# A graph attention layer: denominator matmuls of two steps issued together, a mask ring of four slots, and a bias matmul over all 128 rows

**Profile.** One profiled execution on the slowest core, in us unless ns is written; L12 is line 12 of the kernel. 1 busy time (PEld: TensorE's weight loads), 2 busy tenths in 40 slices (PEclk: granted clock), 3 DMA queues, 4 the chain that ended last, 5 costly groups with the idle time before them and its releaser, 6 DMA issues.

```text
span 1900.1 us, 32717 instructions
## 1 busy us (share of the span) xinstructions
PE 1770.1 (93%) x10286; PEld 1253.2 (66%) x10286; DVE 1608.9 (85%) x2404; ACT 1305.2 (69%) x1733; POOL 460.2 (24%) x414
## 2 busy tenths in 40 slices
PE   6978779999989998999999998999989998999998
PEld 6865336666666666766666666666666666666677
DVE  7869898989888998889888998889888988889831
ACT  4546567777767777777767776777767776777732
POOL 1120112222212222222222222222212122222222
PEclk9976689999999999999999999999999999999999
DMA  5515656565655555565556555565646555465510
GB/s 210 201 36 205 216 192 200 184 206 178 206 173 188 181 192 185 172 204 188 206 171 206 173 185 176 181 206 178 210 163 216 174 194 170 169 205 186 185 46 22
DMA packets 96151, 339.02 MB, mean 178 GB/s; under 512 B 11747, under 2 KB 12067, under 8 KB 93926
## 3 DMA queue, kind: packets, MB, share of 16 engines
q1 hardware_dynamic: 95974, 336.82, 52.8%
HBM read 319.90 MB, written 16.88 MB: 177 GB/s over the span
## 4 chain that ended last, share of the span: by engine, by line
issue 62%; POOL 15%; PE 14%; DVE 5%; ACT 2%; DMA 1%; POOLq 0%; SPq 0%; ACTq 0%; DVEq 0%; PEldq 0%
POOL m_lo L445 9%; POOL arena L435 5%; PE bank L848 3%; PE bank L949 3%; PE bank L965 3%; DVE arena L714 1%; PE bank L895 1%; DVE arena L702 1%; PE bank L834 1%; PE bank L896 1%; PE bank L903 1%; DMA arena<-in_adj_tiles 1%; DMA arena<-in_fc_wt 1%; ACT mneg L523 0%; ACT mpos L522 0%
## 5 line engine op out<-in xcount | busy, mean ns | idle before, releaser
L522 ACT ACTIVATE mpos<-arena 128x1024 fp32r<-128x1024 bf16 x512 | 542.3, 1059 | 297.1 <-PE bank L903 152.9
L714 DVE SCALAR_TENSOR_TENSOR arena<-arena 128x1024 bf16<-128x1024 int32 x512 | 674.1, 1317 | 29.6 <-DVE arena L750 4.5
L702 DVE TENSOR_SCALAR arena<-arena,negd 128x512 bf16<-128x512 f32 x1024 | 532.5, 562 | 105.5 <-ACT mneg L523 90.8
L523 ACT ACTIVATE mneg<-arena 128x1024 fp32r<-128x1024 bf16 x512 | 535.6, 1046 | 0.0
L895 PE MATMUL bank<-mpos,wpos 128*128 128x512 f32 x1024 | 458.6, 448 | 53.4 <-ACT mneg L523 28.7
L445 POOL TENSOR_TENSOR m_lo<-arena,m_hi 128x256 fp32r<-128x256 f32 x256 | 215.0, 844 | 927.0 <-ACT m_hi L532 927.0
L896 PE MATMUL bank<-mneg,wneg 128*128 128x512 f32 x1024 | 415.4, 406 | 0.0
L895 PEld LDWEIGHTS bank<-mpos,wpos 128*128 128x128 f32 x1024 | 199.5, 195 | 144.1 <-ACT mneg L523 39.9
L530 ACT ACTIVATE arena<-bank,fc_bias 128x256 f32<-128x256 f32 x256 | 118.7, 464 | 189.1 <-PE bank L949 165.2
L965 PE MATMUL bank<-fc_hi,m_hi 128*128 128x512 f32 x512 | 229.2, 448 | 11.6 <-POOL m_lo L445 10.1
L896 PEld LDWEIGHTS bank<-mneg,wneg 128*128 128x128 f32 x1024 | 200.7, 196 | 43.7 <-issue 14.4
(11 more groups left out here) (112 smaller groups left out, 1854.9 us busy)
## 6 DMA issues: line engine op xcount, KB each, us to landing
arena<-in_adj_tiles SPq DMA_DIRECT2D x512, 512.0 KB, 3.4
xin<-in_x SPq DMA_DIRECT2D x16, 1024.0 KB, 4.9
arena<-in_x SPq DMA_DIRECT2D x32, 512.0 KB, 4.5
out<-arena SPq DMA_DIRECT2D x32, 512.0 KB, 4.9
arena<-sac_dram SPq DMA_DIRECT2D x49, 256.0 KB, 6.9
arena<-in_fc_wt SPq DMA_DIRECT2D x2, 2048.0 KB, 9.8
fcw<-in_fc_wt SPq DMA_DIRECT2D x2, 128.0 KB, 2.8
arena<-in_fc_b SPq DMA_DIRECT2D x1, 256.0 KB, 4.4
```

Of the source, the lines that this page charges most:

```text
L522: act.activation(mpos[:, q % RM, :], src, ACT.Relu, scale=2.0).then_inc(masks, 1)
L523: act.activation(mneg[:, q % RM, :], src, ACT.Relu, scale=-2.0).then_inc(masks, 1)
L702: ins = dve.tensor_scalar(sign_ring[:, q % RM, u * BLK:(u + 1) * BLK], s_bc[:, par, :], negd[:, j:j + 1], 0.5, ALU.is_ge, ALU.subtract)
L714: dve.scalar_tensor_tensor(out=sign_ring[:, q % RM, :], in0=adj_ring[:, q % RA, :], scalar=0.0, in1=sign_ring[:, q % RM, :], op0=ALU.is_gt ...
```

**Timings so far.**

| what | value |
|---|---|
| median of 3 runs | 1907.4 us (1902.84 to 1910.76) |
| span of the profiled execution | 1900.1 us |
| TensorE matmul (PE) busy | 1770.1 us, 93% |
| VectorE (DVE) busy | 1608.9 us, 85% |
| ScalarE (ACT) busy | 1305.2 us, 69% |
| GpSimd (POOL) busy | 460.2 us, 24% |
| L903, two groups of 1024 matmuls | 204.4 and 204.5 us busy, 396 ns of one |
| from 300 to 1800 us: PE idle, ended by ACT L522 | 4.1 us in 14 waits |
| from 300 to 1800 us: PE idle, ended by POOL L445 | 9.0 us in 14 waits |
| from 300 to 1800 us: PE idle that waits for nothing shown | 26.9 us in 6 waits |
| from 300 to 1800 us: DVE idle before L702, ended by ACT L523 | 82.5 us in 145 waits |

**Reference program.**

```python
# x: 8192 x 512, adj: 8192 x 8192 int32
h = layernorm(x, ln1_g, ln1_b)
Wh = h @ W                                    # 512 -> 64
e = (Wh @ a[:64, 0])[:, None] + (Wh @ a[64:, 0])[None, :]
e = where(e >= 0, e, 0.2 * e)
att = softmax(where(adj > 0, e, -9e15), axis=1)
x = x + (att @ Wh) @ fc_w.T + fc_b
h2 = layernorm(x, ln2_g, ln2_b)
m = gelu(h2 @ fc1_w.T + fc1_b) @ fc2_w.T + fc2_b   # 512 -> 1024 -> 512
return x + m
```

**Change tried.** The denominator matmuls of an even step are left for the odd step behind it, where those of both steps are issued together, eight in a row. The mask ring gets four slots; the ring of `sign` keeps two, under a name of its own (`RS`). The matmul that puts in the bias of the second layer now reads all 128 rows of its two operands; the rows of `bias3` beyond the third are set to zero once. A DMA scratch is made smaller, which gives room for the masks.

```diff
-RM = 2
+RM = 4
+RS = 2
+DQ = 2
...
-        sign_ring = part(16, 4).bitcast(BF16).rearrange("p (r n) -> p r n", r=RM)
+        sign_ring = part(16, 4).bitcast(BF16).rearrange("p (r n) -> p r n", r=RS)
...
-            act.sem_inc(masks, 2 * RM)
+            act.sem_inc(masks, 2 * RS)
...
-                        src = sign_ring[:, q % RM, :]
+                        src = sign_ring[:, q % RS, :]
                         act.activation(mpos[:, q % RM, :], src, ACT.Relu, scale=2.0).then_inc(masks, 1)
                         act.activation(mneg[:, q % RM, :], src, ACT.Relu, scale=-2.0).then_inc(masks, 1)
...
                     dve.memset(ones3, 1.0).then_inc(bias_chain, 1)
+                    dve.memset(bias3, 0.0).then_inc(bias_chain, 1)
...
-                for c, (m, dw) in enumerate(((mpos, den_pos), (mneg, den_neg))):
-                    for u in range(PAIR):
-                        j = PAIR * q + u
-                        o = 32 * (2 * c + u)
-                        half = m[:, r, u * BLK:(u + 1) * BLK].bitcast(BF16)[:, 1::2]
-                        ins = pe.matmul(ps_den[o:o + 3, :], dw[:, j, :], half, start=(q == 0), stop=(q == NQ - 1),
-                                        tile_position=(0, o))
-                ins.then_inc(masks_free, 1)
+                if q % DQ == DQ - 1:
+                    for p in range(q - DQ + 1, q + 1):
+                        for c, (m, dw) in enumerate(((mpos, den_pos), (mneg, den_neg))):
+                            for u in range(PAIR):
+                                j = PAIR * p + u
+                                o = 32 * (2 * c + u)
+                                half = m[:, p % RM, u * BLK:(u + 1) * BLK].bitcast(BF16)[:, 1::2]
+                                ins = pe.matmul(ps_den[o:o + 3, :], dw[:, j, :], half, start=(p == 0),
+                                                stop=(p == NQ - 1), tile_position=(0, o))
+                    ins.then_inc(masks_free, DQ)
...
-                        pe.matmul(ps_y[t][:, :], ones3[0:3, :], bias3[0:3, :], start=True, stop=False)
+                        pe.matmul(ps_y[t][:, :], ones3, bias3, start=True, stop=False)
...
-    nc = bacc.Bacc("TRN2", target_bir_lowering=False, num_devices=1)
+    nc = bacc.Bacc("TRN2", target_bir_lowering=False, num_devices=1, dynamic_dma_scratch_size=1024)
```

More of the change, by code:

```diff
@@ L676, in prepare @@
                     dve.memset(ones3, 1.0).then_inc(bias_chain, 1)
+                    dve.memset(bias3, 0.0).then_inc(bias_chain, 1)
                     for p3 in range(3):
                         dve.tensor_copy(tail3, row3).then_inc(bias_chain, 1)
-                        dve.wait_ge(bias_chain, 1 + 3 * p3 + 1)
+                        dve.wait_ge(bias_chain, 2 + 3 * p3 + 1)
                         if p3 == 0:
@@ L687, in prepare @@
                         dve.tensor_tensor(row3, row3, tail3, ALU.subtract).then_inc(bias_chain, 1)
-                        dve.wait_ge(bias_chain, 1 + 3 * p3 + 3)
+                        dve.wait_ge(bias_chain, 2 + 3 * p3 + 3)
                     dve.sem_inc(bias3_made, 1)
@@ L701, in sign @@
                     j = PAIR * q + u
-                    ins = dve.tensor_scalar(sign_ring[:, q % RM, u * BLK:(u + 1) * BLK], s_bc[:, par, :],
+                    ins = dve.tensor_scalar(sign_ring[:, q % RS, u * BLK:(u + 1) * BLK], s_bc[:, par, :],
                                             negd[:, j:j + 1], 0.5, ALU.is_ge, ALU.subtract)
@@ L713, in mask_sign @@
                 dve.wait_ge(adj_in[q % RA], ib * (16 * NQ // RA) + 16 * (q // RA + 1))
-                dve.scalar_tensor_tensor(out=sign_ring[:, q % RM, :], in0=adj_ring[:, q % RA, :], scalar=0.0,
-                                         in1=sign_ring[:, q % RM, :], op0=ALU.is_gt, op1=ALU.mult
+                dve.scalar_tensor_tensor(out=sign_ring[:, q % RS, :], in0=adj_ring[:, q % RA, :], scalar=0.0,
+                                         in1=sign_ring[:, q % RS, :], op0=ALU.is_gt, op1=ALU.mult
                                          ).then_inc(signed, 1)
```

**After the run.** New time over old: 0.9736, so faster.

The changed kernel took 1858.2 us (median of 4 runs, 1850.67 to 1862.48). The kernel before took 1909.1 us in 4 runs on the same occasions. The ratio is 0.9736, with a 95% interval of 0.9706 to 0.9765: 51 us faster. The profiled execution of the changed kernel spans 1857.7 us.

The account below looks back on a forecast made before the run. TensorE was taken to bound the kernel in blocks 1 to 15. Gains of 60 us (joined groups) and 3 us (bias), less 6 us (VectorE), gave 57 us off 1907: 1850 us predicted, range 1822 to 1884 us.

Parts of the forecast that it names:

- The price of a group: Wide-to-narrow changes on TensorE: 0.30 us per group for going in and out, paid once per two steps; 240 pairs, at most 72 us.
- three reasons: Joined groups: same PSUM rows, weight loads meanwhile, and a dense piece hiding some exit cut 0.30 to 0.25 us, 60 us.
- The strongest way to slower: Joined group: second four run one behind the other, 0.92 instead of 0.23 us, about 2000 us; chance of slower 0.03.
- What is given back: VectorE, 88% busy, comes near its own limit and gives some 6 us back.
- The ring: Mask ring: four slots by themselves bring almost nothing (4.1 us of TensorE idle before L895); they make delayed release harmless.
- The bias matmul: Second layer's bias: going from three rows to 128 saves about 0.1 us, 32 times, 3 us.
- its own two terms, 0.07 and 0.11 us: Two bias matmuls take 0.53 us against 0.46 for two wide pitches; the wide one behind is late by 0.11 us.
- The sum: Whole kernel: 60 us from joined groups plus 3 from the bias, less 6 for VectorE: 57 us of 1907.

**Why the prediction was right, and where its terms were off.**

**The main cause.** The kernel went from 1909.1 to 1858.2 us, ratio 0.9736 (0.9706 to 0.9765), because the narrow denominator matmuls of two steps stand next to each other, and TensorE goes into and out of them half as often. From start to start, two groups with the wide matmuls around them took 2.00 us, and the joined one with the plain distances of the other step takes 1.67. With the four-slot ring, the release in twos and the wide bias kept, but the eight matmuls split into two fours around the wide ones, the kernel took 1896.0 us (ratio 0.9968). Putting the fours side by side is thus worth 38 us by the medians, 44 by the ratios.

**The price of a group** was read rightly. The prediction took 0.30 us for going in and coming out once, from distances between starts, where the mean duration in the records (396 ns) says nothing. In the changed kernel a joined group and the other step's plain distances take 0.33 us less than two groups took where the second layer stands behind both. The prediction then cut its 0.30 us to 0.25 (60 us in all), for three reasons: the second four use the same PSUM rows, they load weights meanwhile, and a dense piece behind a group hides some of the exit. The traces show no cost of the first two: the second four started 0.22 us behind the first, and their weights were loaded while those streamed. The third is small: a group adds 0.55 us ahead of the second layer and 0.52 to 0.53 ahead of other work. Over six whole blocks, in two kernels without the `m_lo` wait told below, the change saved 27.7 us for 96 pairs. That is 0.29 us a pair, or 69 us in all, with ring and bias in it. Against that stand the prediction's 60 us and 3 for the bias: the size was nearly right, while two of the reasons for the cut were not.

The Trainium skill, TensorEngine Tiling (Array Packing), Key Properties, says that "Changing tiling mode (not just tile) drains the TensorE". The trace shows no drain as such, but the distances agree: they are 0.32 us where wide and narrow matmuls meet, 0.23 between wide ones, and 0.22 between the two fours, where the tiles come round again but the mode stays. The same section says that different tiles can load weights and multiply in parallel; the four of a group start within 0.01 us here.

**The strongest way to slower**, that the second four would run one behind the other because they write the same columns again, did not happen: all four of the second group start within 0.01 us.

**What is given back** was put at 6 us and to VectorE's account. This is the step that failed most: it measured 15 to 20 us, and its mechanism was only half of the truth. The time goes at one point, the sixth of eight pieces of the second layer in each half of a block: TensorE waits for the sixth `m_lo` of GpSimd, which stands in GpSimd's order behind an `rstd` that waits for VectorE, though its own input is ready 2.4 us earlier. TensorE's distance at this point was 0.75 us on the mean before (0.32 without a wait) and 1.16 after (0.23 without one). With the `m_lo` put ahead of the `rstd`, the changed kernel took 1830.2 us, 28 us less. The kernel before took 1896.4 us with the same edit, ratio 0.9965, 7 to 9 us less. So the change brings 66 to 70 us without this wait and about 51 with it, and the wait took back some 15 to 20 us. VectorE was the slow link there, but by one wait in a badly placed order, not by its load over the block: with the order changed, the kernel ran 28 us faster with the same work on VectorE.

**The ring** was put at almost nothing, because TensorE's idle time ahead of its wide matmuls that ended with ScalarE was only 4.1 us. Alone (with the smaller DMA scratch) it made the kernel 9 us faster (1895.0 us, ratio 0.9953, 0.9937 to 0.9969). What failed here was to look only at the waits that the bounding engine has on the ring itself. From 300 to 1750 us ScalarE waited 136.9 us for the narrow matmuls, and VectorE 78.6 us for ScalarE; with four slots those were 2.0 and 67.3 us. The distance at the sixth `m_lo` shortened too, from 0.75 to 0.58 us, which is 5 of the 9 us. The path from the ring to this wait is argued and not shown, and the other 4 us are not located.

**The bias matmul** was put at 3 us, as 32 times about 0.1; its own two terms, 0.07 and 0.11 us, add up to 0.18, and it does not say what became of the rest. In the changed kernel the bias stands behind wide matmuls. There three rows cost 0.27 us more than 128 (1.19 against 0.92 us from start to start), but only in every second half. In the others TensorE waits at this place for the first `m_lo` of the half and takes 1.2 us either way. That makes some 4 us. With three rows put back, the kernel took 1860.8 us, ratio 0.9780 (0.9755 to 0.9805), against 1858.2 us and 0.9736 (0.9706 to 0.9765). The intervals overlap, so no run shows how much of these 4 us reaches the end.

**The sum.** The prediction had 63 us of gain, 6 of loss, 57 in all; the runs show 66 to 70 us of gain without the `m_lo` wait, 15 to 20 of loss to it, about 51 in all. So the nearness of the two results is not mainly luck, but it owes something to it: the gain was 3 to 7 us larger than forecast, the loss 9 to 14, and a ring counted as nothing stands against a price that was cut for reasons which do not hold.

**What to carry to other kernels.**

Count how often TensorE changes between full-size matmuls and matmuls placed on a part of the array, and price a change by the distances between starts, not by the durations; here it was about 0.3 us for each group on top of its stream, and joining two groups cost nothing but a deeper ring. A price read where one kind of work stands behind a group need not hold for all groups: here it was 0.33 us a pair at one place and 0.29 on the average of six blocks. When the bounding engine gets faster by some per cent, look for waits that it already has on short operations of a mostly idle engine, and see whether something that waits for a third engine stands ahead of them in program order. A deeper ring can pay even where the bounding engine hardly waits for it: here 9 us, of which 5 show at a wait for another engine.

**What the runs showed of the hardware that was not expected.**

Narrow matmuls that return to the same four column positions follow the first four at 0.22 us, as closely as full-size matmuls follow each other (0.23 us), with their weights loaded during the stream of the first. A matmul that reads three rows of its operands has a price of entry and exit like the narrow ones: 0.33 us before it and 0.33 us, instead of 0.23, behind the wide one that follows. The same bias matmul over 128 rows has none (four distances in 0.92 us) where the matmul behind it has its input. More rows were cheaper than fewer.
